# Norm statistics inside the stage that makes x, divided and rotated per batch, and a staggered quantised stage

### What is the reference?

```python
x = x + _L0_xattn_ref(_layernorm(x), ctx_1024, ...)   # 16 heads of 64, layer norm again inside
x = x + _L0_ffn_ref(_layernorm(x), ...)               # 8 experts, top 2, gelu
x = x + _L1_xattn_ref(_layernorm(x), ctx_1024, ...)   # 16 heads of 16
x = x + _L1_ffn_ref(_layernorm(x), ...)               # quantised, below
x = x + _L2_xattn_ref(_layernorm(x), ctx_1024, ...)   # 16 heads of 64, masked
x = x + _L2_ffn_ref(_layernorm(x), ...)               # 8 experts, computed densely
x = x + _L3_xattn_ref(_layernorm(x), ctx_1024, ...)   # 16 heads of 16, masked
x = x + _L3_ffn_ref(_layernorm(x), ...)               # rms norm, causal self-attention with rotation, 8 experts top 2

def _L1_ffn_ref(x, w1, conv_w, conv_b, w2):
    def act_quant(x):
        scale = 127.0 / jnp.clip(jnp.max(jnp.abs(x), axis=-1, keepdims=True), 1e-05)
        return jnp.clip(jnp.round(x * scale), -128, 127) / scale
    def weight_quant(w):
        scale = 1.0 / jnp.clip(jnp.mean(jnp.abs(w)), 1e-05)
        return jnp.clip(jnp.round(w * scale), -1, 1) / scale
    def bit_linear(x, w):          # act_quant(x) @ weight_quant(w).T
        ...
    h = bit_linear(x, w1)          # 256 -> 1024
    h = depthwise_conv1d(h.transpose(0, 2, 1), conv_w, conv_b).transpose(0, 2, 1)   # 3 taps along the tokens
    h = jax.nn.silu(h)
    return bit_linear(h, w2)       # 1024 -> 256
```

### What was edited?

- `tile_stats` takes the statistics of one tile right after the stage before has written that tile of x; the own statistics loops of the norms go. Variance and power are done per batch, and the first normed tile waits for batch 0 only.
- The quantised stage is written anew. Its weights are rounded at the end of layer 0's expert stage, while the expert results are on their way. Its loop has five slots; slot s does the eight chunks of batch s and the four token tiles of batch s-1 in turn, and the norm and rounding of batch s+1. Hidden values have two buffers (`ys`). Subtracting the rounding constant moves into ScalarE's copies out of PSUM; the rounded hidden values are transposed as fp32 instead of bf16, and `down` writes over the PSUM bank that `turn` used.
- GpSimd's rotation of a batch waits for that batch's projection instead of all.

Below is the diff, cut to its core. In the `bit_` functions only the lines of the new version are kept; the removed ones are those functions as they stand above. The layers' other stages call `tile_stats` behind their write of x as the dense one here does.

```diff
...
+        def tile_stats(dve, nx, t):
+            sg = nx.sig
+            if nx.x_from is not x0:
+                dve.wait_ge(nx.x_from[0], nx.x_from[1] + t + 1)
+            dve.bn_stats(stats[:, t, :], nx.src[:, t, :]).then_inc(sg("stats_done"), 1)
+            for u in range(max(t - 1, 0), t + (t == T - 1)):
+                dve.wait_ge(*sg.at("stats_done", u + 1))
+                dve.bn_aggr(mv[:, u, :], stats[:, u, :]).then_inc(sg("mv_ready"), 1)
...
         def norm_vector(dve, n):
             sg = n.sig
-            for t in range(T):
-                if t % BT == 0:
-                    dve.wait_ge(n.x_from[0], n.x_from[1] + t + BT)
-                dve.bn_stats(stats[:, t, :], n.src[:, t, :]).then_inc(sg("stats_done"), 1)
-            dve.wait_ge(*sg.at("stats_done", T))
-            for t in range(T):
-                dve.bn_aggr(mv[:, t, :], stats[:, t, :]).then_inc(sg("mv_ready"), 1)
-            dve.wait_ge(*sg.at("rstd_ready", 1))
             with dve.Fori(0, B) as b:
+                dve.wait_ge(*sg.at("rstd_ready", b + 1))
+                hold(dve)
                 for i in range(BT):
...
         def norm_pool(pool, n):
             sg = n.sig
...
-            go = InOrder(pool, *sg.at("rstd_steps", 0), hold)
-            pool.wait_ge(*sg.at("mv_ready", T))
-            hold(pool)
...
-                pool.tensor_tensor(rstd[:, 0, :], var[:, 3, :], rstd[:, 1, :], ALU.mult).then_inc(sg("rstd_ready"), 1)
-            else:
-                pool.tensor_tensor(rstd[:, 0, :], var[:, 2, :], mhalf[:, :], ALU.pow).then_inc(sg("rstd_ready"), 1)
-            assert go.n == steps, go.n
+            go = InOrder(pool, *sg.at("rstd_steps", 0))
...
+                    go(pool.tensor_tensor(var[:, 1, k], var[:, 0, k], mv[:, k, 1], ALU.mult))
+                    go(pool.tensor_scalar(var[:, 2, k], var[:, 1, k], EPS, None, ALU.add))
+                    go(pool.tensor_tensor(var[:, 3, k], var[:, 2, k], mhalf[:, k], ALU.pow))
+                    pool.tensor_tensor(rstd[:, 0, k], var[:, 3, k], rstd[:, 1, k], ALU.mult).then_inc(sg("rstd_ready"), 1)
...
-            for t in range(T):
-                if t % BT == 0:
-                    dve.wait_ge(st.x_from[0], st.x_from[1] + t + BT)
-                dve.bn_stats(stats[:, t, :], X[:, t, :]).then_inc(sg("stats_done"), 1)
-            for b in range(B):
-                dve.wait_ge(*sg.at("stats_done", BT * (b + 1)))
-                for t in range(BT * b, BT * (b + 1)):
-                    dve.bn_aggr(mv[:, t, :], stats[:, t, :]).then_inc(sg("mv_ready"), 1)
             weights(0, 0, 0)
             normed(0)
             normed(1)
...
                     dve.wait_ge(*sg.at("y_done", BT * (m - B) + i + 1))
                 dve.scalar_tensor_tensor(X[:, t, :], PS[:, 4 + 2 * (m % 2) + i // 2, (i % 2) * D:(i % 2 + 1) * D], st.CW[:, e, t:t + 1], X[:, t, :],
                                          ALU.mult, ALU.add).then_inc(sg("y_done"), 1)
+                if e == E - 1 and nx is not None:
+                    tile_stats(dve, nx, t)
...
-            dve.wait_ge(*sg.at("stats_done", T))
-            for t in range(T):
-                dve.bn_aggr(mv[:, t, :], stats[:, t, :]).then_inc(sg("mv_ready"), 1)
-            dve.wait_ge(*sg.at("rstd_ready", 1))
             if st.gamma:
...
+        def pick_vector_end(dve, st, nx):
+            sg = st.sig
             if st.src is not X:
                 dve.wait_ge(*sg.at("own_added", B))
             for b in range(B):
...
                 dve.tensor_tensor(st.z[0][:, blk, :], st.z[0][:, blk, :], st.z[1][:, blk, :], ALU.add).then_inc(sg("z_added"), 1)
                 dve.wait_ge(*sg.at("z_added", b + 1))
                 dve.tensor_tensor(X[:, blk, :], st.z[0][:, blk, :], X[:, blk, :], ALU.add).then_inc(sg("x_done"), BT)
+                if nx is not None:
+                    for t in range(b * BT, (b + 1) * BT):
+                        tile_stats(dve, nx, t)
         def pick_pool(pool, st):
             sg = st.sig
             nu = st.nu
-            pool.wait_ge(st.x_from[0], st.x_from[1] + T)
-            pool.wait_ge(*sg.at("mv_ready", T))
             go = InOrder(pool, *sg.at("rstd_steps", 0))
-            if st.gamma:
-                go(pool.tensor_tensor(var[:, 0, :], mv[:, :, 0], mv[:, :, 0], ALU.mult))
-                go(pool.tensor_tensor(var[:, 1, :], mv[:, :, 1], var[:, 0, :], ALU.add))
-                go(pool.tensor_scalar(var[:, 2, :], var[:, 1, :], EPS, None, ALU.add))
-            else:
-                go(pool.tensor_scalar(var[:, 2, :], mv[:, :, 1], EPS, None, ALU.add))
-            pool.tensor_tensor(rstd[:, 0, :], var[:, 2, :], mhalf[:, :], ALU.pow).then_inc(sg("rstd_ready"), 1)
+            for b in range(B):
...
+        def bit_weights_tensor(pe, st):
             sg = st.sig
             pe.wait_ge(*sg.at("asum_ready", 2))
...
+        def bit_weights_vector(dve, st, free):
             sg = st.sig
...
             go = InOrder(dve, *sg.at("wq_steps", 0))
+            go(dve.tensor_scalar(st.wm, PS[:, 6, 0:2], 1.0 / (HID * D), 1e-5, ALU.mult, ALU.max))
+            go(dve.reciprocal(st.winv, st.wm))
             for k, out in enumerate((st.w1i, st.w2i)):
                 raw = Wff[:, 2048 * k:2048 * k + 2048]
                 go(dve.tensor_scalar(st.wt[:, :], raw, st.winv[:, k:k + 1], MAGIC, ALU.mult, ALU.add))
                 go(dve.tensor_scalar(st.wt[:, :], st.wt[:, :], MAGIC, 1.0, ALU.subtract, ALU.min))
                 go(dve.tensor_scalar(out[:, :, :].rearrange("p a b -> p (a b)"), st.wt[:, :], -1.0, None, ALU.max))
+            assert go.n == 8
+        def bit_tensor(pe, st):
+            sg = st.sig
+            pe.wait_ge(st.x_from[0], st.x_from[1] + T)
+            tp_free = [None]
+            def take():
+                if tp_free[0] is not None:
+                    pe.wait_ge(*tp_free[0])
+            def rows(b):
+                take()
+                pe.wait_ge(*sg.at("xn_ready", BT * (b + 1)))
                 for i in range(BT):
+                    for c in range(DC):
+                        mm = pe.transpose(TP[:, c, i * P:(i + 1) * P], st.xn[b % 2][:, i, c * P:(c + 1) * P], const("ident"))
+                mm.then_inc(sg("ln_turned"), 1)
+                tp_free[0] = sg.at("xi_made", b + 1)
+            def scale(b):
+                take()
+                pe.wait_ge(*sg.at("diag_ready", b + 1))
+                pe.matmul(TP[:, 0, :], onesF[:, :], st.diag[:, :, :].rearrange("p i q -> p (i q)"), start=True, stop=True)\
+                    .then_inc(sg("sbc_full"), 1)
+                tp_free[0] = sg.at("sbc_read", b + 1)
+            def up(n):
+                b, fc = divmod(n, HC)
+                if n >= 2:
+                    pe.wait_ge(*sg.at("h_scaled", n - 1))
+                if fc == 0:
+                    pe.wait_ge(*sg.at("xi_made", b + 1))
+                for c in range(DC):
+                    mm = pe.matmul(MM[:, n % 2, :], st.w1i[:, c, fc * P:(fc + 1) * P], st.xiT[:, c, b * S:(b + 1) * S], start=(c == 0), stop=(c == DC - 1))
+                mm.then_inc(sg("h_full"), 1)
+            def turn(m):
+                b, i = divmod(m, BT)
+                pe.wait_ge(*sg.at("y_ready", HC * (b + 1)))
+                if m >= 2:
+                    pe.wait_ge(*sg.at("x_done", m - 1))
                 for fc in range(HC):
+                    mm = pe.transpose(SC[:, m % 2, fc * P:(fc + 1) * P], st.ys[b % 2][:, fc, i * P:(i + 1) * P], const("ident"))
+                mm.then_inc(sg("y_turned"), 1)
+            def back(m):
+                take()
+                pe.wait_ge(*sg.at("q32_ready", m + 1))
+                for fc in range(HC):
+                    mm = pe.transpose(TP[:, fc // 4, (fc % 4) * P:(fc % 4 + 1) * P], st.q32[:, m % 2, fc * P:(fc + 1) * P], const("ident"))
+                mm.then_inc(sg("q_turned"), 1)
+                tp_free[0] = sg.at("yT_ready", m + 1)
+            def down(m):
+                pe.wait_ge(*sg.at("yT_ready", m + 1))
+                for fc in range(HC):
+                    mm = pe.matmul(SC[:, m % 2, 0:D], st.yT[:, m % 2, fc, :], st.w2i[:, fc, :], start=(fc == 0), stop=(fc == HC - 1))
+                mm.then_inc(sg("o_full"), 1)
+            scale(0)
+            rows(0)
+            up(0)
+            for s in range(B + 1):
+                for j in range(HC):
+                    n = HC * s + j
+                    m = BT * (s - 1) + j // 2
+                    if s < B and j + 1 < HC:
+                        up(n + 1)
+                    if j % 2 == 0 and 1 <= m <= T:
+                        down(m - 1)
+                    if s:
+                        if j % 2 == 0:
+                            turn(m)
+                        else:
+                            back(m)
+                    if s + 1 < B:
+                        if j == 4:
+                            scale(s + 1)
+                        if j == 6:
+                            rows(s + 1)
+                if s + 1 < B:
```

(231 more changed lines are left out.)

262 lines of the change are left out of this document (49 added, 213 removed).

### Where does the old version spend its time?

The page is one execution under the profiler, slowest core; times in us unless marked ns, Lnnn a source line. Parts: engine busy times, 40 slices in busy tenths (PEclk is TensorE's granted clock), DMA queues, the critical chain, the costliest instruction groups (busy, mean ns, idle before and its releaser), DMA issues.

```text
span 2769.6 us, 35429 instructions
## 1 busy us (share of the span) xinstructions
PE 2305.3 (83%) x13930; PEld 1859.4 (67%) x13930; DVE 1381.4 (50%) x2229; ACT 1241.9 (45%) x1858; POOL 515.3 (19%) x353
## 2 busy tenths in 40 slices
PE   6994999959333489989999999999796699957995
PEld 4774999837122257678999999898574344337885
DVE  3655666465654445543333333333454454446665
ACT  3432777624144343334444544444442254424663
POOL 1002788500011200000000000000001200007882
PEclk9996999979655689989999999999898698968998
DMA  3004566500200000000000000100000000025564
GB/s 108 1 1 137 205 225 223 171 29 1 95 0 0 0 1 1 0 31 31 16 16 31 31 16 17 55 1 1 1 1 10 1 2 2 4 69 175 200 208 146
DMA packets 52071, 156.58 MB, mean 57 GB/s; under 512 B 13506, under 2 KB 30671, under 8 KB 40016
## 3 DMA queue, kind: packets, MB, share of 16 engines
q0 software_dynamic: 22080, 104.98, 11.2%
q1 hardware_dynamic: 29840, 49.48, 5.3%
HBM read 139.45 MB, written 18.38 MB: 57 GB/s over the span
## 4 chain that ended last, share of the span: by engine, by line
PE 78%; DVE 11%; issue 4%; POOL 3%; ACT 2%; DMA 2%; SPq 1%; DVEq 0%; POOLq 0%; ACTq 0%
PE PS L458 13%; PE PS L436 13%; PE PS L811 10%; PE PS L828 7%; PE PS L1298 4%; PE PS L1273 4%; PE PS L2255 2%; PE PS L1590 2%; PE PS L1610 2%; PE PS L2268 1%; POOL b_qb L1839 1%; PE PS L1285 1%; PE PS L1247 1%; PE PS L2234 1%; PE PS L1578 1%
## 5 line engine op out<-in xcount | busy, mean ns | idle before, releaser
L584 DVE TENSOR_TENSOR L2f_hl<-L2f_h,L2f_hh 128x512 fp32r<-128x512 f32 x256 | 176.8, 691 | 463.5 <-ACT L2f_hh L510 463.5
L507 ACT ACTIVATE L2f_h<-PS,cols 128x512 f32<-128x512 f32 x256 | 175.9, 687 | 373.4 <-PE PS L436 373.4
L458 PE MATMUL PS<-L2f_w2h,L2f_hl 128*128 128x256 f32 x1024 | 290.2, 283 | 0.0
L458 PE MATMUL PS<-L2f_w2l,L2f_hh 128*128 128x256 f32 x1024 | 290.0, 283 | 0.0
L458 PE MATMUL PS<-L2f_w2h,L2f_hh 128*128 128x256 f32 x1024 | 288.5, 282 | 0.0
L436 PE MATMUL PS<-xh,L2f_w1h 128*128 128x512 f32 x512 | 206.1, 403 | 1.7 <-DVE xl L558 1.7
L436 PE MATMUL PS<-xl,L2f_w1h 128*128 128x512 f32 x512 | 203.7, 398 | 0.0
L458 PEld LDWEIGHTS PS<-L2f_w2h,L2f_hh 128*128 128x128 f32 x1024 | 195.4, 191 | 11.8
L458 PEld LDWEIGHTS PS<-L2f_w2l,L2f_hh 128*128 128x128 f32 x1024 | 195.2, 191 | 11.8
L436 PE MATMUL PS<-xh,L2f_w1l 128*128 128x512 f32 x512 | 203.0, 397 | 0.0
L458 PEld LDWEIGHTS PS<-L2f_w2h,L2f_hl 128*128 128x128 f32 x1024 | 196.6, 192 | 0.0
(11 more groups left out here) (501 smaller groups left out, 5938.3 us busy)
## 6 DMA issues: line engine op xcount, KB each, us to landing
Wff<-in_L_w SPq DMA_DIRECT2D x18, 1024.0 KB, 4.8
Wraw<-in_L_wkv SPq DMA_DIRECT2D x2, 2048.0 KB, 9.1
L0f_z<-L0f_back SPq DMA_DIRECT2D x8, 512.0 KB, 7.4
L3f_z<-L3f_back SPq DMA_DIRECT2D x8, 512.0 KB, 7.4
X<-in_x SPq DMA_DIRECT2D x1, 2048.0 KB, 9.0
Wraw<-in_L_wq SPq DMA_DIRECT2D x2, 1024.0 KB, 11.2
Wraw<-in_L_wo SPq DMA_DIRECT2D x2, 1024.0 KB, 13.2
L0f_rows<-L0f_XN SPq DMA_DIRECT2D x4, 512.0 KB, 5.1
```

The source lines that it names most:

```text
L458: mm = pe.matmul(out, st.hT[hi][:, n % 4, i * P:(i + 1) * P], st.w2[e % 2][wi][:, fc, :], start=(fc == 0 and i % 2 == 0 and k == 0), stop= ...
L507: act.activation(st.h32[:, n % 4, :], PS[:, n % 4, :], ACT.Gelu, bias=bias)
L584: dve.tensor_tensor(st.hT[1][:, n % 4, :], st.h32[:, n % 4, :], st.hT[0][:, n % 4, :].bitcast(F32), ALU.subtract)\
```

### How long did it take before?

| | |
|---|---|
| time before, median of 3 | 2772.63 us (2771.72 to 2772.96) |
| profiled execution, its own time | 2771.39 us |
| span of its trace | 2769.6 us |
| PE busy | 2305.3 us, 83% |
| DVE busy | 1381.4 us, 50% |
| ACT busy | 1241.9 us, 45% |
| POOL busy | 515.3 us, 19% |
| quantised stage and the norms' seams, granted clock | 0.59 to 0.65 |
| attention and dense expert stages, granted clock | 0.97 to 0.99 |

### What happened to the run time?

New time over old: 0.9419, so faster.

The changed kernel takes 2609.0 us, median of four runs (2605.94 to 2620.72), against 2772.37 us before: a ratio of 0.9419, 95% interval 0.9389 to 0.9448, so 163 us less. Its profiled span is 2604.1 us, 165.5 us shorter than before. PE is busy for about as long as before (2296.8 us), but that is now 88% of the span; the mean granted clock went from 0.895 to 0.927.

A forecast was written before the change was run, and what follows sets the result against it. It took norm waits at the seams and single-tile handoffs in the quantised stage to bound the kernel. From 2772.6 us it took 72 us for the stage and 67 us for the seams: 2634 us, between 2606 and 2666.

The forecast's parts named there:

- That the seams wait for the norm and the quantised stage for handoffs: Whole change: at seams every engine waits for the norm; in the quantised stage engines pass single tiles and TensorE mostly idles.
- Front of the quantised stage, about 13 us, and first slot, 25 us: Quantised stage: front shrinks from 54.7 us to about 13 us; first slot, batch 0's up-projections plus next norm, 25 us.
- The rounding of the weights fits into the wait for the expert results: Before the quantised stage: the weights' 13 us move into the wait for the expert outputs.
- Middle slots at 45 us, last slot at 42 us: Quantised stage: three middle slots take 45 us each, a tile's loop being about 11 us; the last takes 42 us.
- GpSimd's subtraction lay on the chain and went: Quantised stage: GpSimd's subtraction, 16 times 2.77 us, lies on the chain and goes.
- VectorE has 36 us of work in a slot, a tile's loop of 45 us for four sets the pace: Middle slots: VectorE has some 36 us of work, but a tile's loop takes about 11 us, so 45 us each.
- Seams, 67 us in all: Between stages: about 28 us saved at the self-attention, the other norms 10, 3, 0, 6, 10 and 10 us.
- the statistics land in VectorE's idle time: Inside the stages: the norms' statistics, moved there, land in VectorE's idle time.
- The strongest way to end slower, 70 us a slot: Quantised stage: in-order queues serialise five slots at 70 us each, statistics cancel the seam gains, 2848 us; slower had chance 0.02.

### Why the time fell by more than predicted

The main cause of the measured outcome is the overlap of two batches in the quantised stage. Of the 165.5 us that the span lost, 102.4 us lie in the stretch with that stage. With each batch doing its eight chunks and then its four token tiles again, and nothing else undone, the kernel took 2679.95 us instead of 2609.0 us, and the stage was 66 us longer. Nearly all of the other 36 us stayed gone in that run, with the stage at 252.5 us against 287.5 us in the kernel before. Behind them is the shorter front: from the last x of the attention to the first peak of a token tile (the largest value, which its rounding needs) it is 39.4 us, and it was 83.4 us before (697.02 to 780.44 us). At the seams between the stages 63 us went: with the statistics put back behind each stage about 33 us came back, with the rotation put back behind all projections 13 us. The other 17 us were not taken apart by a run. By the traces some 5 us of them are a higher granted clock inside the self-attention (its three long batches took 191.2 us before and 185.8 us after). GpSimd's power over sixteen columns, 2.93 us each time, is the likeliest for the rest; the quantised stage and the dense experts had it per batch already, at 1.04 and 1.13 us.

In what follows a tile's loop is the way of one token tile through the engines: transposes (TensorE), peak (VectorE), rounding (ScalarE), transposes back (TensorE), copy (ScalarE), down-projection (TensorE). A slot is one of the five turns of the new stage; the middle three hold the chunks of one batch and the tiles of another.

- **That the seams wait for the norm and the quantised stage for handoffs.** Right. At the seams the statistics and GpSimd's power over sixteen columns stood before the first normed tile (5.29 us and 8.88 us at the self-attention); now the first normed tile comes 3.8 us after the start of the last statistics, of which 2 us are clearing buffers.
- **Front of the quantised stage, about 13 us, and first slot, 25 us.** Right: 39.4 us together. The rounding of the weights fits into the wait for the expert results, as foretold: VectorE is done with it at 551.1 us, the results land at 551.3 us.
- **Middle slots at 45 us, last slot at 42 us.** This is the step that failed. They took 36.8, 39.4, 33.6 and 37.6 us, in all 147 us instead of 177 us, which is 30 us. The prediction had summed a tile's loop to about 11 us. With the overlap taken out, and TensorE at half clock (granted 0.50 from 724.9 to 762 us), the same loop measures 9.96 us: transpose 1.72, peak with its small operations 1.83, rounding 1.21, back 1.96, copy 1.12, down 1.89, and handoffs. That is one microsecond less a tile, 16 us in all. The kernel before showed these durations but for the transposes back (1.03 us, in bf16) and the copy (1.02 us, from bf16). The rest is TensorE's clock, which the prediction left at what it had been, and the way round the loop in the middle slots.
- **TensorE's clock in that stage.** It was granted 0.60 before and 0.74 after, the chunks' matmuls of one batch filling the waits of the other's tiles. At full clock (2.4 GHz) a tile's transposes took 0.89 us and its down-projection 1.05 us; at half (1.2 GHz) 1.72 and 1.89 us. A tile with the clock at 1.00 took 7.77 us, 1.7 us of the difference from 9.96 us being these two, and the twelve of the middle slots 9.15 us on average. The Trainium skill, "TensorE: Matmul & The Clock Gate", Part 1, says that the throttled state is the default and activity releases it; the runs agree, 0.60 without the overlap and 0.74 with it, for the same matmuls.
- **GpSimd's subtraction lay on the chain and went.** True, and yet it was worth nothing alone: without the overlap a tile takes 9.96 us without GpSimd and took 9.6 us with it. The kernel before had the next tile transposed ahead, and did a tile's copy while GpSimd worked on the next one. TensorE's new queue has the next tile's transposes (1.72 us) behind the down-projection, the copy (1.12 us) stands before it, and the transposes back are fp32 (1.96 us instead of 1.03 us for bf16, both at half clock). No run tried the new operations, batch by batch, in the old order, so 66 us is what the overlap is worth against this order. In the overlapped stage the pass is dear again: put back, it cost 46.7 us, 2.9 us for each of sixteen tiles.
- **VectorE has 36 us of work in a slot, a tile's loop of 45 us for four sets the pace.** VectorE was indeed not full: it was busy 33.9, 32.5 and 24.8 us in windows of 39.5, 39.4 and 33.6 us over the three middle slots, and it stood idle before ten of their twelve peaks, for 0.2 to 1.8 us. But the loop as it was summed isn't what the chain shows there. In eight of the twelve tiles it goes from the peak through VectorE's next chunk (scaling, two taps) and ScalarE's silu to the copy, past the rounding and the transposes back. The tile of 7.77 us is one of them (start us, us, what, in the changed kernel; pieces under 0.5 us left out):

```profile
811.68 1.24 DVE b_sc L2067
813.67 0.57 issue
814.24 0.75 DVE b_t L2057
815.02 0.76 DVE b_t L2060
815.83 0.51 issue
816.34 1.10 ACT b_yT L1985
817.49 1.05 PE PS L1918 x8
818.54 0.89 PE PS L1904 x8
819.45 1.24 DVE b_sc L2067
```

  The first `issue` is the time of the scaling (813.63 us, 0.69 us long), the second that of silu (815.81 us, 0.63 us). The transposes back of this tile were done at 815.93 us, 0.4 us before the copy began: the two ways are nearly equally long, and the engines' order of work, not the work of any one of them, sets the pace. With GpSimd's subtraction put back the rounding and the transposes back are on the chain in every tile.
- **Seams, 67 us in all.** 63 us (165.5 less 102.4), so nearly right, by errors that cancel. Into the first expert stage 5.9 us came instead of 10 us, and around the dense experts 2.4 us instead of 6 us: where an attention's last tiles have no other matmuls to hide behind, a tile's statistics (0.5 us) stand between its x and the next tile's weights and each such tile is longer by that much, 8.32 us instead of 7.79 us with the statistics behind the stage. So "the statistics land in VectorE's idle time" held except in those tails. From the queries of layer 3's attention to the last router 41 us went instead of 38 us, and 6 us of that is one batch of the self-attention that ran at a granted clock of 0.97 instead of 0.87. What decides the clock in that stage stays open: in the three traces that have the same code there, this batch took 59.3 to 62.1 us and the one before it 60.4 to 64.9 us; in the two that take the statistics outside the stage it took 66.8 and 66.9 us, and the one before it 60.4 and 67.9 us.
- **The strongest way to end slower, 70 us a slot.** It didn't come: the longest slot is 39.4 us.

### What carries over to other kernels?

When a stage passes one tile from engine to engine, time the whole loop of a tile and then give the engines another batch's work to do in its gaps; that was worth 66 us here, while taking one pass out of the loop and lengthening others was worth nothing. Follow the order of each engine's work as well as the tile: in the overlapped slots the chain went through the other batch's chunk. Here TensorE's granted clock rose with it, so price the matmuls at both levels that the trace shows, with the current one as the pessimistic end. A small operation moved "into idle time" of an in-order engine is free only while that engine has slack between its input and its next output: look at the last tiles of the stage, where other work has run out.

### What did the runs show that was not expected?

- GpSimd needs 2.77 us for a one-input subtraction over 128x1024 fp32 with bf16 output and 2.83 us for it in place, where ScalarE's copy of 128x1024 out of PSUM with the same subtraction takes 1.105 us, and VectorE's one-input fp32 operation over twice as many elements, 128x2048, 1.23 us. The Trainium skill, "GPSIMD Engine Reference", section 4.1, calls one-input elementwise work on GpSimd roughly line-rate, in a row that sets it against VectorE; here the measurement decides, and per element GpSimd takes 4.6 times as long as VectorE.
- With GpSimd's subtraction put back into the overlapped stage, VectorE's second tap operation over 128x512 took 854 ns on average instead of 752 ns, and the stage's VectorE time rose from 131.5 to 138.4 us for the same operations. So VectorE is slower in the stage in which GpSimd's passes run; the first tap rose less, from 745 to 767 ns. Why, and whether GpSimd is slowed too, isn't shown here.
- ScalarE's subtraction in the copy is nearly free: 1.105 us with the bias, against 1.024 us for the plain copy of 128x1024 fp32 in the changed kernel with GpSimd subtracting again.
- The clock differed more between stretches of the kernel before than the table ahead gives: at the seams it was granted at 0.54 (2443 to 2500 us) to 0.74 (1180 to 1205 us), in the self-attention's batches at 0.87 to 1.00.
